# Maxima of the attention scores turned through the score banks and negated by ScalarE

**Trace summary.** How to read it: one execution, slowest core, us unless ns; L and a number is a source line. 1 busy time by engine, 2 the same in 40 slices (tenths; PEclk the granted TensorE clock), 3 DMA queues, 4 the chain that set the end, 5 groups by cost and what they waited for, 6 DMA issues and landing times.

```text
span 924.8 us, 15164 instructions
## 1 busy us (share of the span) xinstructions
PE 731.8 (79%) x4993; PEld 359.5 (39%) x4993; DVE 589.7 (64%) x992; ACT 486.1 (53%) x985; POOL 247.8 (27%) x392
## 2 busy tenths in 40 slices
PE   1884589888888898989887856792099999999970
PEld 1441122222222232222222654451056666666650
DVE  5578689998889989998980477431034444444434
ACT  3572277777777777787777423240033343333320
POOL 1584011011111110111010031677523333333330
PEclk9996599999999999999999955896599999999995
DMA  6134102222221121222211000111201111111109
GB/s 189 62 121 158 38 4 72 72 73 72 70 66 54 52 67 47 63 72 73 73 37 37 1 0 1 40 52 52 63 26 42 40 44 44 41 41 41 41 14 272
DMA packets 62849, 56.15 MB, mean 61 GB/s; under 512 B 8429, under 2 KB 54824, under 8 KB 62780
## 3 DMA queue, kind: packets, MB, share of 16 engines
q1 hardware_dynamic: 57580, 45.51, 18.0%
q0 software_dynamic: 4320, 8.47, 2.8%
q10 hardware_dynamic: 880, 1.28, 0.4%
HBM read 33.26 MB, written 22.48 MB: 60 GB/s over the span
## 4 chain that ended last, share of the span: by engine, by line
PE 48%; DVE 24%; issue 6%; POOL 6%; ACT 5%; DMA 4%; SPq 4%; DVEq 0%; ACTq 0%; POOLq 0%
DVE mx L848 18%; PE ps L1121 9%; PE ps L1257 7%; PE ps L1270 7%; PE ps L1271 7%; POOL x_scr L584 6%; PE ps L1107 5%; ACT arena L676 4%; PE ps L1075 3%; PE ps L1249 3%; SPq L432 2%; PE ps L1092 2%; DMA k_scr<-arena 2%; SPq L511 1%; PE ps L1193 1%
## 5 line engine op out<-in xcount | busy, mean ns | idle before, releaser
L848 DVE TENSOR_REDUCE mx<-ps 128x2 f32<-128x1024 f32 (+3 forms) x352 | 341.2, 1024 | 28.1 <-PE ps L1075 27.9
L676 ACT ACTIVATE arena<-ps 128x512 f32<-128x512 f32 x576 | 300.2, 604 | 76.6 <-PE ps L1107 75.1
L1107 PE MATMUL ps<-arena 51*128 51x512 bf16 (+4 forms) x768 | 177.3, 329 | 23.2 <-ACT arena L676 19.0
L1075 PE MATMUL ps<-arena 48*128 48x512 bf16 (+4 forms) x768 | 164.9, 343 | 32.4 <-DVE mx L848 27.7
L1121 PE MATMUL ps<-arena,v_all 128*9 128x512 f32 (+3 forms) x1536 | 154.7, 490 | 10.1 <-ACT arena L676 10.0
L1006 DVE TENSOR_TENSOR v_all<-v_all,ps 128x512 f32<-128x512 f32 x71 | 48.8, 687 | 119.7 <-PE ps L1271 119.7
L600 POOL DMA_INDIRECT y_scr<-v_all,idx_u x71 | 69.4, 977 | 149.5 <-ACT v_all L735 143.3
L1107 PEld LDWEIGHTS ps<-arena 63*128 63x128 bf16 (+1 forms) x768 | 51.5, 94 | 136.1 <-ACT arena L676 110.6
L554 POOL CAST m_part<-m_neg 16x128 bf16<-16x128 f32 x32 | 9.0, 280 | 355.1 <-DVE m_neg L858 355.1
L1001 DVE COPY v_all<-ps 128x512 f32<-128x512 f32 x71 | 49.1, 692 | 48.8 <-PE ps L1249 48.8
L742 ACT ACTIVATE v_all<-ps 128x512 f32<-128x512 f32 x71 | 42.4, 597 | 68.4 <-PE ps L1270 68.4
(11 more groups left out here) (148 smaller groups left out, 747.0 us busy)
## 6 DMA issues: line engine op xcount, KB each, us to landing
v_all<-x_scr SPq DMA_DIRECT2D x71, 65.0 KB, 1.8
arena<-y_scr SPq DMA_DIRECT2D x16, 256.0 KB, 5.3
x_scr<-zero_sb SPq DMA_DIRECT2D x5, 780.0 KB, 8.8
q_scr<-arena SPq DMA_DIRECT2D x8, 384.0 KB, 3.1
k_scr<-arena SPq DMA_DIRECT2D x8, 384.0 KB, 4.2
arena<-q_scr SPq DMA_DIRECT2D x32, 96.0 KB
arena<-k_scr SPq DMA_DIRECT2D x32, 96.0 KB
x_all<-in_L_attn_x_dram SPq DMA_DIRECT2D x4, 512.0 KB, 8.4
```

What stands on the lines that cost most here:

```text
L676: act.activation(prob[:, rr % 3, j:j + len(prs), 0:w], ps[4 + n % 3][:, 0:len(prs) * w].rearrange("p (j t) -> p j t", t=w), ACT.Exp, scale ...
L848: ins = dve.tensor_reduce(dst[:, :, r:r + n_r, qt % TC], two[:, :, at:at + n_r * w].rearrange("p h (a w) -> p h a w", w=w), AX.X, ALU.max)
L1075: ins = pe.matmul(banks[:, 2 * (n % 2) + h, at:at + w], q_op[i % 3][HALF_ROWS * h:HALF_ROWS * h + rows, r, qt * P:qt * P + P], k_op[i % 3] ...
L1107: ins = pe.matmul(ps[4 + n % 3][:, a * w + at:a * w + at + sw], k_op[i % 3][HALF_ROWS * h:HALF_ROWS * h + rows, pr, kt * P:kt * P + P], q_ ...
```

**Starting point.**

- time, median of 3: 926.47 us (926.22 to 927.62)
- the profiled execution's own time: 926.58 us
- its span: 924.8 us
- TensorE busy: 731.8 us (79%)
- VectorE busy: 589.7 us (64%)
- ScalarE busy: 486.1 us (53%)
- reductions of maxima on VectorE: 352, 341.2 us
- exponentials on ScalarE: 576, 300.2 us
- negating copies of turned maxima on VectorE: 32, 269 to 279 ns each, at 86.0 to 486.5 us

**Reference program.**

```python
pages = jnp.arange(T) // PAGE_SIZE
allowed = pages[None, :] <= pages[:, None]
scores = jnp.einsum('bqhd,bkhd->bhqk', q, k) * scale
scores = jnp.where(allowed[None, None], scores, jnp.finfo(scores.dtype).min)
attn = jax.nn.softmax(scores, axis=-1)
out = jnp.einsum('bhqk,bkhd->bqhd', attn, v).reshape(B, T, E)
return out @ wo
```

**Change tried.** TURN_MAX is no longer a kind of unit. The turned maxima become entries of the score ring, numbered together with the score tiles (AT); ScalarE copies each out with factor -1. A turn is placed after the value products of a round, once the last unit that it needs was issued in an earlier round. LEAD goes from 4 to 6. VectorE waits for a group's turn before it overwrites its maxima, with the next group's.

```diff
-MAX, TURN_MAX, TURN_OUT = range(3)
-LEAD = 4
+MAX, TURN_OUT = range(2)
+LEAD = 6
...
-        i = turn // 2
-        done = todo >= i * NM + (MAX_FIRST if turn % 2 == 0 else NM)
-        if turn < 2 * NG and done and (last[turn] <= n - 2 or todo == NG * NM):
-            here.append((n, TURN_MAX, i, turn % 2))
-            n, turn = n + 1, turn + 1
+        i, c = divmod(turn, 2)
+        if rr >= 0 and turn < 2 * NG and todo >= i * NM + (NM if c else MAX_FIRST) and last[(i, c)] < n0:
+            turns[rr] = [("max", i, c)]
+            turn += 1
...
+def ring_numbers():
+
+    order = list(EXTRAS[-1])
+    for rr in range(-1, LAST):
+        if rr + 1 < LAST:
+            order += [("score", rr + 1, k) for k in range(len(TILES[(rr + 1) % NR]))]
+        if rr >= 0:
+            order += EXTRAS.get(rr, [])
+    return {x: n for n, x in enumerate(order)}
...
+            def empty_max(i, c):
+                n = AT[("max", i, c)]
+                act.wait_ge(s_sc, n + 1)
+                if i >= 1:
+                    act.wait_ge(s_ms, (i * 2 + c - 1) * 4)
+                act.activation(m_neg[:, c], ps[4 + n % 3][0:HG * TC, 0:P], ACT.Copy, scale=-1.0).then_inc(s_ex, 1)
...
                 exps(rr, tiles[3:])
+                if rr >= 1:
+                    for x in EXTRAS.get(rr - 1, []):
+                        empty_max(*x[1:])
...
                 if kind == MAX:
+                    if i >= 1 and c in (0, MAX_FIRST):
+                        dve.wait_ge(s_sc, AT[("max", i - 1, 0 if c == 0 else 1)] + 1)
...
-                elif kind == TURN_MAX:
-                    if i >= 1:
-                        dve.wait_ge(s_ms, (i * 2 + c - 1) * 4)
-                    dve.tensor_scalar(m_neg[:, c], two[0:HG * TC, 0, 0:P], -1.0, None, ALU.mult).then_inc(s_rd, 1)
...
+            def turn_max(i, c):
+                n = AT[("max", i, c)]
+                pe.wait_ge(s_rd, LAST_MAX[(i, c)] + 1)
+                if c == 1:
+                    pe.wait_ge(s_m1, i + 1)
+                if n >= 3:
+                    pe.wait_ge(s_ex, n - 2)
+                pe.transpose(ps[4 + n % 3][0:HG * TC, 0:P], mx[:, c].rearrange("p j t -> p (j t)"),
+                             ident[:]).then_inc(s_sc, 1)
...
                 for x in MAX_SLOTS[rr + 1]:
                     if x[1] != MAX:
                         turn(*x)
+                for x in EXTRAS.get(rr, []):
+                    turn_max(*x[1:])
```

More of the change, by code:

```diff
@@ L87 @@
 TILE_AT = [sum(len(f) for f in TILES[:r]) for r in range(NR + 1)]
-def tile_number(rr, k=0):
-    return rr // NR * TILE_AT[NR] + TILE_AT[rr % NR] + k
-MAX, TURN_MAX, TURN_OUT = range(3)
-LEAD = 4
+MAX, TURN_OUT = range(2)
+LEAD = 6
 MAX_UNITS = [[(3, 0, r, 0, W)] for r in range(PAIRS)]
@@ L108, in max_slots @@
 def max_slots():
-    slots, n, todo, turn = [], 0, 0, 0
-    last = {}
+    slots, n, todo, turn = [], 0, 0, 2
+    last, turns = {}, {-1: [("max", 0, 0), ("max", 0, 1)]}
     for rr in range(-1, LAST):
-        here = []
+        here, n0 = [], n
         for k in range(NM + LEAD if rr < 0 else len(TILES[(rr + 1) % NR]) // 2):
@@ L118, in max_slots @@
                 here.append((n, MAX, i, u))
-                last[2 * i + (0 if u < MAX_FIRST else 1)] = n
+                last[(i, 0 if u < MAX_FIRST else 1)] = n
                 n, todo = n + 1, todo + 1
-                if rr < 0 and todo == MAX_FIRST + 1:
-                    here.append((n, TURN_MAX, 0, 0))
-                    n, turn = n + 1, 1
-        i = turn // 2
-        done = todo >= i * NM + (MAX_FIRST if turn % 2 == 0 else NM)
-        if turn < 2 * NG and done and (last[turn] <= n - 2 or todo == NG * NM):
-            here.append((n, TURN_MAX, i, turn % 2))
-            n, turn = n + 1, turn + 1
+        i, c = divmod(turn, 2)
+        if rr >= 0 and turn < 2 * NG and todo >= i * NM + (NM if c else MAX_FIRST) and last[(i, c)] < n0:
+            turns[rr] = [("max", i, c)]
+            turn += 1
         if rr >= 1 and (rr - 1) % NR in ENDS:
@@ L133, in max_slots, with scored @@
     slots.append([(n, TURN_OUT, NG - 1, 1)])
-    return slots
-MAX_SLOTS = max_slots()
+    assert turn == 2 * NG
+    return slots, turns, last
+MAX_SLOTS, EXTRAS, LAST_MAX = max_slots()
 TURN_AT = {(x[2], x[3]): x[0] for s in MAX_SLOTS for x in s if x[1] == TURN_OUT}
-MAX_TURN_AT = {(x[2], x[3]): x[0] for s in MAX_SLOTS for x in s if x[1] == TURN_MAX}
-LAST_MAX = {x[2]: x[0] for s in MAX_SLOTS for x in s if x[1] == MAX}
 N_UNITS = MAX_SLOTS[-1][-1][0] + 1
+def ring_numbers():
[6 more added lines that the diff above has]
+    return {x: n for n, x in enumerate(order)}
+AT = ring_numbers()
+def scored(rr):
+    return AT[("score", rr, len(TILES[rr % NR]) - 1)] + 1
 def build(nc, x, wq, w_down, wk_up, wv_up, wo, gate_w, gate_k, up_k, down_k, sh_gate, sh_up, sh_down,
@@ L485, in _ @@
                 if i + 3 < NG:
-                    sp.wait_ge(s_sc, tile_number(NR * (i + 1)))
+                    sp.wait_ge(s_sc, scored(NR * i + NR - 1))
                     load(i + 3)
@@ L550, in split @@
                 k = (i * 2 + c) * 4
-                pool.wait_ge(s_rd, MAX_TURN_AT[(i, c)] + 1)
+                pool.wait_ge(s_ex, AT[("max", i, c)] + 1)
                 if i >= 1:
@@ L670, in exps @@
                     prs, h = TILES[rr % NR][k]
-                    n = tile_number(rr, k)
+                    n = AT[("score", rr, k)]
                     act.wait_ge(s_sc, n + 1)
@@ L684, in outputs @@
                 act.activation(o_sb[:, c], o_ps, ACT.Copy).then_inc(s_ob, 1)
+            def empty_max(i, c):
[4 more added lines that the diff above has]
+                act.activation(m_neg[:, c], ps[4 + n % 3][0:HG * TC, 0:P], ACT.Copy, scale=-1.0).then_inc(s_ex, 1)
+            for x in EXTRAS[-1]:
+                empty_max(*x[1:])
             for k in range(4):
@@ L851, in take @@
                     ins.then_inc(s_rd, 1)
-                    if n == LAST_MAX[i]:
+                    if n == LAST_MAX[(i, 1)]:
                         dve.wait_ge(s_rd, n + 1)
                         dve.tensor_tensor(mx[:, 1], mx[:, 1], mx1[:], ALU.max).then_inc(s_m1, 1)
-                elif kind == TURN_MAX:
-                    if i >= 1:
-                        dve.wait_ge(s_ms, (i * 2 + c - 1) * 4)
-                    dve.tensor_scalar(m_neg[:, c], two[0:HG * TC, 0, 0:P], -1.0, None, ALU.mult).then_inc(s_rd, 1)
                 else:
@@ L1084, in turn @@
                 pe.wait_ge(s_rd, n - 1)
[L1085 to L1092, removed]
-                ins.then_inc(s_dq, 1)
+                pe.wait_ge(s_ob, i * 2 + c + 1)
+                for t in range(TC):
+                    ins = pe.transpose(bank[:, t * P:t * P + P], o_sb[:, c, t * P:t * P + P], ident[:])
+                ins.then_inc(s_dq, 1)
+            def turn_max(i, c):
[7 more added lines that the diff above has]
+                             ident[:]).then_inc(s_sc, 1)
             def score(rr, k):
@@ L1097, in score @@
                 c, tiles = ROUNDS[r]
-                w, n = round_width(r), tile_number(rr, k)
+                w, n = round_width(r), AT[("score", rr, k)]
                 prs, h = TILES[r][k]
@@ L1115, in add_values @@
                 c, tiles = ROUNDS[r]
-                pe.wait_ge(s_ex, tile_number(rr + 1))
+                pe.wait_ge(s_ex, scored(rr))
                 if tiles == (0,) and rr > 0:
@@ L1132, in _ @@
             for n, kind, i, c in MAX_SLOTS[0]:
[L1133 to L1137, removed]
+                maxima(n, i, c, 1)
+                maxima(n, i, c, 0)
+                if n == MAX_FIRST:
+                    turn_max(0, 0)
+                elif n == NM:
+                    turn_max(0, 1)
             for k in range(len(TILES[0])):
```

**Estimate beforehand.** It took VectorE (22.89 us busy of each 25.30 us attention group) to bound the kernel, TensorE just behind at 22.56. 926.5 us less 15 for the groups plus 1.5 for the lead gave 913 us, range 903 to 922.

**Effect.** The edit saved 1.1% of the run time.

The changed kernel takes 916.73 us (median of 4, 916.23 to 917.15), against 926.71 us (926.22 to 927.62) before. The ratio is 0.9891, 95% interval 0.9874 to 0.9908: 10.0 us less.

What follows compares the result with a forecast made beforehand.

Steps and rivals of the forecast that it cites:

- That VectorE's gaps behind the copies were the thing to remove, and that the change removes them: Attention: VectorE, busiest engine, waits 0.56 and 0.55 us after its two copies a group; the change takes both out.
- The most that could come, put at 1.65 us a group: VectorE in attention: two copies of 0.27 us plus waits of 0.56 and 0.55 us, 26 us over 16 groups.
- The net of 1.0 us a group, 15 us, with the idle time at the output turns left alone: Attention groups: 1.0 us net over some 15 groups; idle 0.59 and 0.31 us at output turns unchanged.
- TensorE's share of 95%: Attention: TensorE keeps all its work and would be 95% busy at 23.65 us a group, limiting the gain.
- the three score places: Score ring: a turned maximum takes one of three places, so next scores run only two tiles ahead of ScalarE.
- ScalarE has room for the copies: Attention: ScalarE gains two copies a group, about 0.25 us each, and has 5.5 us to spare.
- The charge of 1 to 2 us for the longer lead: Attention's ends: up to 2 x 1.22 us of reduction before first scores, tail without maxima one round earlier.
- The way in which it would have become slower, TensorE standing at the turn until ScalarE frees a score place: Attention: VectorE runs dry, ScalarE waits, each group pays 1.0 us more; 936 us in all, chance of slower 0.08.
- The forecast of 913 us: Whole kernel: likeliest time 926.5 - 15 + 1.5 = 913 us, range 903 to 922, chance of faster 0.86.

**Why the time fell, and why by less than forecast.**

**The main cause.** The 10.0 us came because the turned maxima left the two-place ring through which TensorE hands VectorE its scores. While a turn held one of the two places, TensorE could begin VectorE's next scores only when the reduction in the other place was over: the reduction ended at 311.06 us, TensorE began at 311.11 us, and VectorE went on at 311.79 us. So VectorE stood for 0.56 and 0.55 us behind the two copies of a group. With the turn in the score ring but the negation left on VectorE, the kernel took 917.44 us, as good as the full change's 916.73. With the negation given to ScalarE but the turn left in the old place, it took 926.13 us, as before (926.46 us beside it). The time that went off VectorE is worth next to nothing: a copy of 0.27 us amid reductions delays the next one by 0.12 us.

**That VectorE's gaps behind the copies were the thing to remove, and that the change removes them:** right, as those two runs show.

**The most that could come, put at 1.65 us a group:** too large. It counted the copies at their full 0.27 us and then the idle time. The gap between the reductions is what a group can win, and it was 0.74 + 0.73 = 1.47 us, since each copy overlaps the reduction before it. The Trainium skill, page "VectorE: DVE Perf Modes", section "The DRAIN you can't avoid", says that a following instruction that is not held starts before the pipeline of the one before it has emptied; by that rule, the trace agrees, with 0.08 us of overlap.

**The net of 1.0 us a group, 15 us, with the idle time at the output turns left alone:** this is the step that failed. It measured 0.63 us a group, 8.8 us over the 14 equal ones. The forecast saw that something would come back and looked for it in TensorE's share of 95% and in the three score places. Neither explains it by itself. Without any turns of maxima after the first group a group is only 0.22 us shorter, so the score ring holds little. With 0.78 us of TensorE's work left out in the eighth and ninth round of a group it is 0.16 us shorter; with 1.08 us of VectorE's left out, all of it between the two output turns, 0.28 us.

What took the time back are the waits around the output turns, which the forecast held to be unchanged. Ahead of the first of them stands a path of several engines: TensorE multiplies by the values of the last round (0.98 us), ScalarE copies the output out and then takes an exponential that the next step needs (the copy starts at 309.52 us, the exponential ends at 310.62), TensorE multiplies by the next values (1.05 us) and turns the output (0.59 us). From the start of this path to VectorE's division it is 3.85 us before (312.15 to 316.00 us) and 3.85 us after (308.48 to 312.33 us). Before, VectorE came late, delayed by the copies' gaps: its reductions ended 3.26 us into the path and it waited 0.59 us. Now they end after 2.82 us and it waits 1.03 us; another 0.32 us stands before the second turn, and 0.10 us behind the first. Together 0.86 of the 1.47 us are gone again. Work left out inside this path, 0.74 us of TensorE's busy time in the third and tenth round of a group (those whose results the two output turns carry out), shortened the group by 0.85 us and the kernel to 904.02 us.

The output turn uses the ring of the maxima too, but its place is not what VectorE waits for here. The last reduction ended at 311.30 us, so that the place of the next unit was free from then on, and TensorE began that unit only at 312.35 us, because in its program order it stands behind the value products and the turn:

```profile
311.64 0.66 PE L1108 MATMUL ps<-ident,o_sb 128*128 128x128 f32 x4
312.13 0.27 PE L1118 MATMUL ps<-ident,mx 128*16 128x128 f32 x1
...
312.35 0.39 PE L1096 MATMUL ps<-arena 48*128 48x512 bf16 x1
```

A unit moved ahead of those value products would be the test of this; it was not tried, nor was a cut at any other point of the path.

**ScalarE has room for the copies:** right. Each took 0.27 us (0.25 was forecast), and with or without them on ScalarE the time is the same within 0.7 us.

**The charge of 1 to 2 us for the longer lead:** the right way and somewhat small, with another reason. With four units of lead the changed kernel took 914.15 us, 2.6 us less. 1.6 us of it are 0.11 us in each group: with six units TensorE turns a half's maxima right behind the output turn, and VectorE waits 0.10 us more there, while with four the turn comes a round later and the wait is gone. Two reductions ahead of the first scores, as the forecast had it, could not be seen: the start of attention varies by 3 us between traces.

**The way in which it would have become slower, TensorE standing at the turn until ScalarE frees a score place:** did not come. All that the two turns and copies cost in their new place is 0.22 us a group.

**What no step of the forecast held:** the part after the last output turn was 1.0 us shorter. Most of it is TensorE's clock, not the change's doing as far as was seen. Windows of the kernel before and of the kernel after, around the first projection behind attention:

```profile
517.00:520.00 3.00, 3.00 (x15) 2.77 (x14) 0.23 (x1) 1.08 (x2) 0.00 (x0) 0.50 0.00 0
```

```profile
508.00:510.00 2.00, 1.75 (x16) 1.51 (x15) 0.07 (x1) 1.05 (x2) 0.00 (x0) 1.00 0.00 0
```

The granted clock was 0.50 there before and 1.00 after, and the same eight products took 1.92 us and 1.17 us in the chains of waits, 0.75 us of the difference. The first output turn, 1.0 us later, offsets it; it lies within the 120.1 to 123.1 us over which that turn came in all kernels traced.

The forecast of 913 us was 3.7 us too low, inside its range, and nearer than its terms: 15 us for the groups were 6.2 us too many, and against that it charged 1.5 us outside the steady groups, where 1.2 us were saved. That these two misses partly cancel is luck.

**What to carry to other kernels.**

An idle stretch of 0.55 us behind a copy of 0.27 us is a sign that the copy's place, not its engine, is the cost: ask which ring slot it holds, and try it in another ring before it is given to another engine. When a gap is taken out of a loop of engines, look for the next point at which the engine waits for the end of a long path through the others (here the output turn); its wait in the list of before is only what is left after the gap that delays the engine, and it grows when that gap goes. Hold the start of that path, not the wait, against the engine's own list. Shares of busy time of 89 to 91% on two engines did not tell what a microsecond was worth: 0.78 us of TensorE's work was worth 0.16 us in one pair of rounds, and 0.74 us was worth 0.85 us in another.

**What the runs showed of the hardware.**

- Four matmul groups that write 32 partitions each run side by side: eight instructions of 512 columns took 1.04 us, and six took 1.04 us. The Trainium skill, page "TensorE: Matmul & The Clock Gate", section "Part 3: Packing small matmuls — row/col tiling", says that matmuls in different 32-wide tiles of the array run at once; by that rule, the trace agrees. An experiment that left out one of them took away no time.
- Less work made the kernel before slower. With half of the columns left out in two rounds of a group, its granted clock fell to 0.50 within attention, in one case after a microsecond with TensorE busy for 0.46, and the median rose from 927.19 to 932.45 us. The same cut in the changed kernel left the clock at 1.00 from 120 to 450 us. The Trainium skill says on the same page, in the section "A second HAM failure mode: psum-queue depth-cycling", that short idle times between groups of matmuls, in a kernel that goes round PSUM banks, can make the clock swing between its two levels; by that rule, the trace agrees in this one kernel, and not in the kernel before and the changed kernel, which go round the same banks at 1.00 all through the steady groups.
- A copy of 16 x 128 on VectorE shows 0.27 us and delays the next reduction by 0.12 us.
